# Rotated keys and the first chunk of queries of the context attention, made in the step before

## The chip, the core and the metric

The kernel runs on one core of a Trainium2 chip. The metric is device microseconds of one execution, from the first to the last instruction of the program on that core; lower is better. All data is float32.

## The reference, cut to what matters

The program is a decoder of twelve blocks over a batch of four sequences of 512 tokens with width 128. The block that matters is a small transformer of four layers inside it. Each layer is a self-attention, an attention over a context of 154 tokens and an MLP, each with a residual. Both attentions have 8 heads of 64; the first 32 of the 64 entries of every query and key are rotated by their position.

```python
def attn_block(xq, ctx, Wq, Wk, Wv, Wo, bo, pe_q, pe_k, mask):
    q = (xq @ Wq).reshape(b, n, HEADS, DH).transpose(0, 2, 1, 3)
    k = (ctx @ Wk).reshape(b, j, HEADS, DH).transpose(0, 2, 1, 3)
    v = (ctx @ Wv).reshape(b, j, HEADS, DH).transpose(0, 2, 1, 3)
    q = apply_rope(q * DH ** (-0.5), pe_q)
    k = apply_rope(k, pe_k)
    a = jax.nn.softmax(jnp.einsum('bhid,bhjd->bhij', q, k), axis=-1)
    return jnp.einsum('bhij,bhjd->bhid', a, v).transpose(0, 2, 1, 3).reshape(b, n, INNER) @ Wo + bo
```

In the context attention `ctx` is the same in all four layers, but every layer has weights of its own; the queries come from the running sequence after an RMS norm.

## The kernel before, in words

Two sequences, the lanes, are worked on in one pass, and the program makes two passes. The list of steps goes layer by layer; within a layer the order is self-attention of lane 0, of lane 1, context attention of lane 0, of lane 1, MLP of lane 0, of lane 1. There are thus 4 x 2 x 2 = 16 context attentions, and the step before one is lane 1's self-attention (for lane 0) or lane 0's context attention (for lane 1). Every engine has its own program, written out step after step, and runs it in order; semaphores join them. Each step has one of three sets of semaphores, cleared by SyncE when the step three before is over (`fresh` waits for that).

A context attention (`L1Cross`, lines 1686 to 1688, which only sets `cross` in `L1Attention`, line 1564) begins with a **front**, a table of products that TensorE writes in turn into four PSUM banks (`pe_table`, line 352): the first key chunk k0 (128 x 154), the first query chunk q0 (128 x 512), k1, q1 and two products for the values. A chunk holds two heads. ScalarE copies the values out (line 403). VectorE turns keys and queries with `rope` (line 367): a shuffle of partitions (line 372), a product with the cosines (line 374, or 376 with the queries' scale) and a product of the shuffled part with the sines (line 379); POOL adds the two parts (`rotate`, line 1637). On VectorE the front stands behind the preceding step's residual sum (line 902), and between its two pairs stand two sums of squares and their mean for the next step's norm (lines 447 and 452; line 443 is POOL's power for it).

The rest is `Attention` (line 479). A context attention has four **rounds**, one per chunk, and six iterations; a self-attention has eight rounds, two per chunk. In iteration i TensorE makes the scores of round i (line 576, four banks, each waiting for the exponential or the maximum that read it a round ago), transposes the spread reciprocals of a finished chunk (line 587), transposes the probabilities of round i-1 (line 607) and multiplies those of round i-2 with the values (line 625). VectorE makes the maxima (line 740; line 736 in the self-attention), reciprocals (751), two of four copies of transposed probabilities (655) and the normalised output (762). ScalarE makes the exponentials (708) and the other two copies (653). POOL spreads the reciprocals (671). At the end line 771 makes the output projection.

**Late products** are put into these iterations: `late` maps an iteration to product numbers. TensorE issues them at the end of the iteration (line 1624), into the next of the three PSUM banks that the transposes use in turn; `seq` notes for every use of a bank who empties it, and three uses later TensorE waits for that. VectorE turns a late product at the head of the next iteration, ahead of its maxima, and POOL adds it ahead of its spread. Before the change a context attention has k2, q2 late in iteration 0, k3, q3 in iteration 1, and in iteration 2 "X", the transposes of the next step's normalised input (line 821), which ScalarE copies to `XT` (line 830). A self-attention has its third and fourth pairs late in iterations 1 to 4, and X in 2.

The tile `picked` belongs to other blocks (an earlier mixture of experts and the first block's context attention) and is idle in these four layers.

Of the kernel before, what the change touches and what calls it, by code (L numbers as in the profile page):

```python
# [8 lines left out]
ALU = mybir.AluOpType  # L9
# [4 lines left out]
P = 128  # L14
# [136 lines left out]
class Lane:  # L151


    def __init__(self, sb, n):
        self.X = sb(f"X{n}", [P, NT, P])
# [50 lines left out]
def build(nc, io):  # L206
    ctx = ExitStack()
    with ctx:
# [270 lines left out]
        class Attention:  # L479
# [3 lines left out]
            def __init__(self, heads, dh, nkeys, added=None, causal=False, keys=None, queries=None,  # L483
                         banks=None, split="ADDA", exes=None, late=None, warm=(), turn_first=True):
                self.heads, self.dh, self.nkeys, self.added, self.causal = heads, dh, nkeys, added, causal
                self.keys, self.queries = keys, queries
                self.ctx = nkeys == CTX
                self.kc = CK if self.ctx else P
                self.nch = nkeys // self.kc
                self.slot = {8: 32, 64: 64, P: P}[dh]  # L490
                self.hpc = P // self.slot
                self.chunks = heads // self.hpc
                self.w = 2 if self.ctx else 1
                self.nq = 4 * self.w // self.hpc
# [7 lines left out]
                self.x_done = self.g_done = self.f_done = None  # L502
                self.warm = warm
                self.turn_first = turn_first
                self.late_at = {}
                done = {"A": 0, "D": 0}
                self.also(0)
                self.recip_at = []
                for rd in range(self.rounds + 1):
                    if rd >= 1 and rd % self.rpc == 0:  # L510
                        self.recip_at.append(len(self.seq))
                        done["A"] += 1
                        self.seq.append(("A", done["A"]))
                    self.first.append(len(self.seq))
                    for k in range(4 if rd < self.rounds else 0):
                        done[split[k]] += 1
                        self.seq.append((split[k], done[split[k]]))
                    self.also(rd + 1)

            def also(self, i):  # L520

                for j in self.late.get(i, ()):
                    self.late_at[j] = len(self.seq)
                    self.seq.append((j, 1) if j in ("X", "G", "F") else ("P", 2 * j + 2))

            def late_bank(self, j):
                return self.banks[self.late_at[j] % len(self.banks)]
# [15 lines left out]
            def value(self, h, c):  # L543
                w = self.heads * self.slot
                return V[0:self.kc, c * w + h * self.slot:c * w + (h + 1) * self.slot]

            def out_chunk(self, c):
                return QT[:, c, :]

# [3 lines left out]

            def evacuated(self, eng, r, s):
                e, n = self.seq[s]
                eng.wait_ge({"A": r.turned_act, "D": r.turned_dve, "P": r.evac_dve, "X": self.x_done,
                             "G": self.g_done, "F": self.f_done}[e], n)

            def pe(self, pe, r, ready=(), beside=None, wo=None, fill=None, valued=(), late=None, fill_at=1):
                nb = len(self.banks)  # L560
                for i in range(self.steps):
                    if i == fill_at and fill:
                        fill(pe)
                    if i < self.rounds:
                        rd, c = i, i // self.rpc
                        if rd % self.rpc == 0 and self.queries:
                            pe.wait_ge(*self.queries(c))
                        for lo in range(0, 4, self.hpc):
                            for a in range(self.w):
                                for k in range(lo, lo + self.hpc):  # L570
                                    qts, j = self.item(rd, k)
                                    N = self.width(qts)
                                    if rd >= 1 and a == 0:
                                        pe.wait_ge(r.negmax if self.added else r.exped, 4 * rd + k - 3)
                                    strip = slice(self.slot * j, self.slot * (j + 1))
                                    ins = pe.matmul(S4[k][:, a * N:(a + 1) * N],  # L576
                                                    QT[strip, c, qts[a] * P:(qts[a] + 1) * P],
                                                    self.keys(c)[strip, 0:N], start=True, stop=True)
                                    if a == self.w - 1:
                                        ins.then_inc(r.scores, 1)  # L580
# [983 lines left out]
        class L1Attention(RootMeanSquare):  # L1564
# [5 lines left out]
            def __init__(self, *a):  # L1570
                RootMeanSquare.__init__(self, *a)
                L, w, cross = self.L, self.w, self.cross
                NK = CTX if cross else SEQ
                src = L.CT if cross else L.XT
                kc, nch = (CK, 2) if cross else (P, NT)
                self.NK, self.src = NK, src
                self.order = [(m, c) for c in range(4) for m in "kq"]
                self.att = Attention(8, 64, NK, added=None if cross else (lambda h, qt: L.maskb[:, :]),
                                     keys=lambda c: KT[:, c, 0:NK],
                                     queries=lambda c: (self.r.rotated, 2 * c + 2),  # L1580
                                     late={0: [4, 5], 1: [6, 7], 2: ["X"]} if cross else {1: [4], 2: [5, "X"], 3: [6], 4: [7]})
                ropes = [([self.product(j)], P, self.size(j), "D", "rope", self.dest(j), self.turning(j)) for j in range(4)]
# [17 lines left out]

            def before(self, j):
                if self.cross:
                    return (self.r.rotated, j - 3) if j >= 4 else None
                return (self.r.rotated, j) if j >= 5 else None

            def product(self, j):
# [10 lines left out]
            def late_pe(self, pe, j):  # L1617
                if j == "X":
                    self.nxt.pe_head(pe, self.att.late_bank(j))
                    return  # L1620
                if j == 4:
                    pe.wait_ge(self.r.evac_dve, self.front.d)
                    pe.wait_ge(self.r.evac_act, self.front.a)
                pe.matmul(self.att.late_bank(j)[:, 0:self.size(j)], *self.product(j), start=True, stop=True  # L1624
                          ).then_inc(self.r.proj, 1)

            def late_dve(self, dve, j):
                dve.wait_ge(self.r.proj, self.front.j1 + j - 3)
                rope(dve, self.r, self.att.late_bank(j)[:, 0:self.size(j)], self.dest(j), *self.turning(j))

            def rotate(self, pool, j):
                r, d, part = self.r, self.dest(j), self.part(j)
                pool.wait_ge(r.evac_dve, 2 * j + 2)
                if not self.cross and j >= 2:
# [3 lines left out]

            def pool(self, pool):
                self.fresh(pool)  # L1640
                self.rotate(pool, 0)
                self.rotate(pool, 1)
                self.prev.pool_tail(pool)
                if self.prev.tail_parts == 1:
                    self.nxt.pool_head(pool)
                self.rotate(pool, 2)
                self.rotate(pool, 3)
                if self.prev.tail_parts > 1:
                    self.nxt.pool_head(pool)
                self.att.pool(pool, self.r, self.rotate)  # L1650
# [1 line left out]
            def pe(self, pe):  # L1652
# [3 lines left out]
                pe_table(pe, r, self.front)  # L1656
                self.prev.took(pe)
                self.att.x_done = self.nxt.r.xT
                self.att.pe(pe, r, ready=[(r.evac_act, self.front.a), (r.evac_dve, self.front.d)], wo=self.w("wo"),
                            late=self.late_pe)  # L1660
                self.att.project(pe, r, self.w("wo"), 2, 3)
# [1139 lines left out]
```

## Time and profile before

| | |
|---|---|
| three runs | 4056.41, 4059.58, 4065.5 us; median 4059.58 |
| the profiled execution | 4062.76 us |
| its span, mean granted TensorE clock | 4061.1 us, 0.973 |
| TensorE busy | 3737.5 us, 92% |
| VectorE busy | 2716.3 us, 67% |
| ScalarE busy | 1981.0 us, 49% |
| POOL busy | 1016.3 us, 25% |

The span is the time from the first to the last instruction of the profiled execution; its own time has 1.7 us more. Busy shares are means over twelve blocks with different limits. PE is TensorE, PEld its weight loads, DVE is VectorE, ACT is ScalarE, SP is SyncE. In a timeline each line is a start in us from the span's start, a length, the engine, the line of the program, the operation, output and inputs, and in brackets the idle time before it with the instruction that ended it. Ends of matmuls are modelled, and matmuls overlap; the distance between two starts is the better price.

### The profile page before, as it was taken

To read this page: it belongs to the slowest core of one execution; us is meant where nothing else is said; L and a number is where in the kernel's file an instruction comes from. 1 tells how busy PE (TensorE), PEld (TensorE's weight loads), DVE (VectorE), ACT (ScalarE), POOL (GpSimd) and SP (SyncE) were. 2 spreads that over 40 slices of the span, in tenths; PEclk is the share of its full clock that TensorE was granted. 3 is DMA by queue.
4 is the path that set the end of the run, shared out by engine and by line. 5 is a ranking of instruction groups with operands and counts; after the bars stand their busy time and mean duration, and the time that the engine had idled before them with its cause. 6 is when DMAs were issued, how large, how long until landed. Compare 5 with 4: busy or idle time off the path is not lost. (4 is left out here: it accounts for less than half of the span.)

```text
span 4061.1 us, 70254 instructions
## 1 busy us (share of the span) xinstructions
PE 3737.5 (92%) x22984; PEld 2305.7 (57%) x22984; DVE 2716.3 (67%) x8004; ACT 1981.0 (49%) x5746; POOL 1016.3 (25%) x1109
## 2 busy tenths in 40 slices
PE   6999899999999998999879998999999999989997
PEld 4645446556565664566546444455655656645665
DVE  3787767777767745775347877677777677457663
ACT  1732345555555532675327224455555555317653
POOL 0154323332323201101201553233223232010012
PEclk8999999999999999999979999999999999999998
DMA  2100000000000011010110000000000100200101
GB/s 78 43 18 1 1 24 18 24 18 24 1 35 8 2 51 55 2 69 25 53 40 22 17 1 7 18 18 24 18 24 1 38 4 2 76 30 2 69 24 56
DMA packets 37447, 105.83 MB, mean 26 GB/s; under 512 B 3552, under 2 KB 28640, under 8 KB 33632
## 3 DMA queue, kind: packets, MB, share of 16 engines
q1 hardware_dynamic: 35040, 97.11, 6.8%
q0 software_dynamic: 2048, 4.20, 0.3%
q8 instruction: 194, 3.18, 0.3%
q14 instruction: 165, 1.35, 0.1%
HBM read 92.25 MB, written 9.04 MB: 25 GB/s over the span
## 5 line engine op out<-in xcount | busy, mean ns | idle before, releaser
L625 PE MATMUL ps_O<-wide,V 128*64 128x256 f32 (+4 forms) x5152 | 597.8, 394 | 1.8 <-ACT wide L653 1.8
L708 ACT ACTIVATE EX<-NB,neg 128x154 f32<-128x154 f32 (+3 forms) x768 | 402.6, 530 | 114.9 <-DVE neg L736 114.9
L671 POOL COPY RX<-recips 128x256 f32<-128x256 f32 (+2 forms) x356 | 157.5, 442 | 1113.4 <-DVE recips L751 1109.1
L576 PE MATMUL ps_S<-KT,QT 64*128 64x154 f32 (+7 forms) x1936 | 375.8, 458 | 60.0 <-POOL QT L1637 25.4
L762 DVE TENSOR_TENSOR QT<-ps_O,RS 128x512 f32<-128x512 f32 x212 | 146.6, 691 | 390.3 <-PE ps_O L625 389.7
L655 DVE COPY wide<-ps_P 128x512 f32<-128x512 f32 (+4 forms) x528 | 339.9, 647 | 73.2 <-PE ps_P L607 70.2
L625 PEld LDWEIGHTS ps_O<-wide,V 128*64 128x64 f32 (+4 forms) x5152 | 267.4, 127 | 195.0 <-issue 111.6
L576 PE MATMUL ps_T<-KT,QT 64*128 64x154 f32 (+5 forms) x968 | 323.9, 437 | 3.5 <-ACT EX L708 3.5
L576 PE MATMUL ps_OUT<-KT,QT 64*128 64x154 f32 (+5 forms) x968 | 326.9, 436 | 0.1
L607 PE MATMUL ps_P<-consts,EX 128*128 128x128 f32 (+1 forms) x1956 | 293.2, 286 | 25.1 <-ACT RS L662 11.7
L708 ACT ACTIVATE QT<-NB,neg 128x512 f32<-128x512 f32 (+2 forms) x512 | 311.9, 619 | 0.0
L443 POOL TENSOR_TENSOR small<-small 128x4 f32<-128x4 f32 x112 | 114.0, 1018 | 777.9 <-DVE small L428 615.4
L653 ACT ACTIVATE wide<-ps_P 128x512 f32<-128x512 f32 (+4 forms) x432 | 241.3, 559 | 124.0 <-PE ps_P L607 124.0
L576 PEld LDWEIGHTS ps_S<-KT,QT 64*128 64x128 f32 (+2 forms) x1936 | 160.3, 189 | 248.2 <-issue 158.9
L607 PEld LDWEIGHTS ps_P<-consts,EX 128*128 128x128 f32 (+1 forms) x1956 | 226.7, 149 | 75.2 <-ACT RS L662 19.7
L607 PE MATMUL ps_P<-consts,QT 128*128 128x128 f32 (+1 forms) x1624 | 240.3, 280 | 23.8 <-DVE wide L655 11.1
L607 PEld LDWEIGHTS ps_P<-consts,QT 128*128 128x128 f32 (+1 forms) x1624 | 178.0, 143 | 86.9 <-issue 37.1
L653 ACT ACTIVATE wide<-ps_O 128x512 f32<-128x512 f32 (+2 forms) x280 | 160.1, 572 | 111.6 <-PE ps_O L607 111.5
L576 PEld LDWEIGHTS ps_OUT<-KT,QT 64*128 64x128 f32 (+2 forms) x968 | 157.0, 191 | 81.0 <-issue 68.6
L736 DVE CUSTOM_DVE_ANT_0 NB<-ps_S,maskb 128x512 f32<-128x512 f32 x256 | 165.9, 685 | 40.9 <-PE ps_S L576 40.9
L771 PEld LDWEIGHTS ps_OUT<-weights,QT 128*128 128x128 f32 x1536 | 178.3, 192 | 24.8 <-issue 24.8
L771 PE MATMUL ps_OUT<-weights,QT 128*128 128x128 f32 x1536 | 190.4, 278 | 0.0
(460 smaller groups left out, 8011.6 us busy)
## 6 DMA issues: line engine op xcount, KB each, us to landing
weights<-in_w_dram SPq DMA_DIRECT2D x10, 1664.0 KB, 6.7
weights<-in_w_dram SPq DMA_DIRECT2D x2, 6148.0 KB, 17.2
weights<-in_w5next_dram SPq DMA_DIRECT2D x6, 1664.0 KB, 7.1
weights<-in_w_dram SPq DMA_DIRECT2D x2, 4200.0 KB, 12.4
weights<-in_reltab_dram SPq DMA_DIRECT2D x2, 4096.0 KB, 13.6
weights<-in_w_dram SPq DMA_DIRECT2D x8, 640.0 KB, 3.9
weights<-in_w_dram SPq DMA_DIRECT2D x5, 832.0 KB, 4.5
weights<-in_w_dram SPq DMA_DIRECT2D x2, 2050.0 KB, 7.6
```

The source lines that it names most:

```text
L443: pool.tensor_tensor(small[:, 36:40], small[:, 32:36], small[:, half:half + 4], ALU.pow).then_inc(r.rstd, 1)
L576: ins = pe.matmul(S4[k][:, a * N:(a + 1) * N], QT[strip, c, qts[a] * P:(qts[a] + 1) * P], self.keys(c)[strip, 0:N], start=True, stop=True)
L607: ins = pe.transpose(self.banks[s % nb][0:self.kc, b * P:(b + 1) * P], ex[:, a * N + kc * self.kc:a * N + (kc + 1) * self.kc], ident)
L625: ins = pe.matmul(O1[self.slot * j:self.slot * (j + 1), q0 * P:(q0 + self.nq) * P], self.value(c * self.hpc + j, kc), self.probs(rd, j)[:, ...
L653: eng.activation(dst, src, ACT.Copy).then_inc(r.turned_act, 1)
L655: eng.tensor_copy(dst, src).then_inc(r.turned_dve, 1)
L671: pool.tensor_copy(RX[:, q0 * P:(q0 + self.nq) * P].rearrange("p (n s) -> p n s", s=self.slot), of.unsqueeze(2).broadcast_to([P, self.nq * ...
L708: ins = act.activation(ex[:, a * N:(a + 1) * N], src, ACT.Exp, bias=neg[:, at:at + 1], scale=-1.0 if self.added else 1.0, accum_out=sums[: ...
L736: ins = dve.tensor_tensor_reduce(NB[:, k, a * N:(a + 1) * N], S4[k][:, a * N:(a + 1) * N], self.added(h, qt), -1.0, HUGE, ALU.add, ALU.min ...
L762: dve.tensor_tensor(self.out_chunk(c), O1[:, :], RS[:, c % 2, :], ALU.mult).then_inc(r.av_sb, 1)
L771: ins = pe.matmul(OUT[:, t * P:(t + 1) * P], self.out_chunk(c)[:, t * P:(t + 1) * P], wo[:, c * P:(c + 1) * P], start=(c + t == 0), stop=( ...
```

## The change

All four key chunks of a context attention and its first query chunk are made in the step before it. That step is the host: lane 1's self-attention or lane 0's context attention. K0 is a bank with key chunks 0 and 1 (2 x 154 columns), K1 one with chunks 2 and 3, Q is query chunk 0. A self-attention as host has them late in iterations 5, 6 and 7, a context attention K0 in 1, K1 in 2, Q in 3. VectorE turns two key chunks with one instruction each of 308 columns; POOL adds them in one. The results lie in `picked`, a part for each lane. The context attention's front keeps q1 and the two values, with q2 late in iteration 0 and q3 in 1; its first scores wait for the host's three sums. On POOL its power for the next norm now stands ahead of the sum of q1, where before the sums of k0 and q0 stood ahead of it.

```diff
-                    self.seq.append((j, 1) if j in ("X", "G", "F") else ("P", 2 * j + 2))
+                    self.seq.append((j, 1) if isinstance(j, str) else ("P", 2 * j + 2))
...
             def evacuated(self, eng, r, s):
                 e, n = self.seq[s]
+                if e in self.ahead_done:
+                    eng.wait_ge(*self.ahead_done[e])
+                    return
...
-                                                    QT[strip, c, qts[a] * P:(qts[a] + 1) * P],
+                                                    self.query(c)[strip, qts[a] * P:(qts[a] + 1) * P],
...
-                self.order = [(m, c) for c in range(4) for m in "kq"]
+                self.order = [("q", c) for c in range(1, 4)] if cross else [(m, c) for c in range(4) for m in "kq"]
+                late = {0: [1], 1: [2], 2: ["X"]} if cross else {1: [4], 2: [5, "X"], 3: [6], 4: [7]}
+                n = L.n
+                self.hosts = n == (0 if cross else 1)
+                if self.hosts:
+                    late = ({0: [1], 1: [2, "K0"], 2: ["X", "K1"], 3: ["Q"]} if cross else
+                            {1: [4], 2: [5, "X"], 3: [6], 4: [7], 5: ["K0"], 6: ["K1"], 7: ["Q"]})
+                store = picked[:, :, :].rearrange("p t d -> p (t d)")
+                self.turnedK = store[:, 616 * n:616 * n + 616]
+                self.partsK = [store[:, 1232 + 308 * i:1540 + 308 * i] for i in range(2)]
+                self.turnedQ = store[:, 1848:2360]
+                keys = (lambda c: self.turnedK[:, c * CTX:(c + 1) * CTX]) if cross else (lambda c: KT[:, c, :])
+                queries = ((lambda c: (self.r.rotated, c) if c else (self.r.ready, 3)) if cross else
+                           (lambda c: (self.r.rotated, 2 * c + 2)))
...
+                self.fronts = 1 if cross else 4
...
+            def ahead_pe(self, pe, j, bank):
+
+                r = self.r
+                self.weights(pe)
+                if j == "Q":
+                    pe.wait_ge(r.xT, 1)
+                    pe.matmul(bank[:, :], self.w("wq")[:, 0:P], self.L.XT[:, :], start=True, stop=True).then_inc(r.part, 1)
+                    return
+                for i in range(2):
+                    c = 2 * int(j[1]) + i
+                    ins = pe.matmul(bank[:, i * CTX:(i + 1) * CTX], self.w("wk")[:, c * P:(c + 1) * P], self.L.CT[:, :],
+                                    start=True, stop=True)
+                ins.then_inc(r.part, 1)
+
+            def ahead_dve(self, dve, j, bank):
+                r, n = self.r, {"K0": 0, "K1": 1, "Q": 2}[j]
+                if n == 0:
+                    self.fresh(dve)
+                dve.wait_ge(r.part, n + 1)
+                if j == "Q":
+                    part, to = flatZ, self.turnedQ
+                    dve.stream_shuffle(part, bank[:, :], HALVES).then_inc(r.part_used, 1)
+                    dve.scalar_tensor_tensor(to, bank[:, :], 0.125, K("cos"), ALU.mult, ALU.mult).then_inc(r.part_used, 1)
+                    dve.wait_ge(r.part_used, 2 * n + 1)
+                    dve.tensor_tensor(part, part, sinq[:, :], ALU.mult).then_inc(r.gate, 1)
+                    return
+                part, to = self.partsK[n], self.turnedK[:, 308 * n:308 * n + 308]
+                two = lambda ap: ap.rearrange("p (c k) -> p c k", c=2)
+                every2 = lambda ap: ap[:, 0:CTX].unsqueeze(1).broadcast_to([P, 2, CTX])
+                dve.stream_shuffle(part, bank[:, 0:308], HALVES).then_inc(r.part_used, 1)
+                dve.tensor_tensor(two(to), two(bank[:, 0:308]), every2(K("cos")), ALU.mult).then_inc(r.part_used, 1)
+                dve.wait_ge(r.part_used, 2 * n + 1)
+                dve.tensor_tensor(two(part), two(part), every2(K("sin")), ALU.mult).then_inc(r.gate, 1)
+
+            def ahead_pool(self, pool, j):
...
+                pool.wait_ge(r.part_used, 2 * n + 2)
+                pool.wait_ge(r.gate, n + 1)
+                pool.tensor_tensor(to, to, part, ALU.add).then_inc(r.ready, 1)
...
             def pool(self, pool):
                 self.fresh(pool)
-                self.rotate(pool, 0)
-                self.rotate(pool, 1)
+                if not self.cross:
+                    self.rotate(pool, 0)
+                    self.rotate(pool, 1)
                 self.prev.pool_tail(pool)
                 if self.prev.tail_parts == 1:
                     self.nxt.pool_head(pool)
-                self.rotate(pool, 2)
-                self.rotate(pool, 3)
+                for j in range(0 if self.cross else 2, self.fronts):
+                    self.rotate(pool, j)
```

## Rows read from the trace of the kernel before

**Rows 1.** Section 1 of the page: busy us, share of the span, instructions.
```profile
PE 3737.5 (92%) x22984; PEld 2305.7 (57%) x22984; DVE 2716.3 (67%) x8004; ACT 1981.0 (49%) x5746; POOL 1016.3 (25%) x1109
```

**Rows 2.** Stretches: length; PE, PEld, DVE, ACT, POOL busy us; clock; DMA share; GB/s.
```profile
642.89:679.89 37.00, 37.00 (x268) 23.70 (x265) 22.89 (x59) 20.09 (x50) 7.00 (x9) 1.00 0.00 2
...
696.89:716.89 20.00, 19.90 (x148) 13.01 (x144) 11.98 (x28) 11.77 (x44) 3.57 (x5) 1.00 0.00 1
...
691.89:696.89 5.00, 5.00 (x25) 4.04 (x27) 3.87 (x12) 4.01 (x18) 1.50 (x2) 0.70 0.00 0
...
3388.94:3393.94 5.00, 4.55 (x22) 3.36 (x20) 3.39 (x11) 3.52 (x17) 1.48 (x2) 0.75 0.00 0
```

**Rows 3.** Timeline of TensorE, lane 1's first context attention: start, length, work, [idle before].
```profile
719.04 0.43 PE L361 MATMUL ps_P<-CT,weights 128*128 128x154 f32 x2
719.30 1.02 PE L361 MATMUL ps_P<-XT,weights 128*128 128x512 f32 x2
...
721.28 1.88 PE L361 MATMUL ps_P<-weights,CT 128*77 128x512 f32 x4
724.12 0.79 PE L576 MATMUL ps_S<-KT,QT 64*128 64x154 f32 x8 [0.96 <-POOL QT L1637]
...
725.96 0.53 PE L1624 MATMUL ps_P<-CT,weights 128*128 128x154 f32 x2 [0.52 <-DVE QT L376]
726.33 1.02 PE L1624 MATMUL ps_P<-XT,weights 128*128 128x512 f32 x2
...
730.78 0.66 PE L607 MATMUL ps_O<-consts,EX 128*77 128x128 f32 x4
731.28 1.04 PE L607 MATMUL ps_P<-consts,EX 128*77 128x128 f32 x8
...
734.69 0.79 PE L576 MATMUL ps_S<-KT,QT 64*128 64x154 f32 x8
...
736.27 0.66 PE L587 MATMUL ps_O<-consts,RX 128*128 128x128 f32 x4
```

**Rows 4.** Timeline of VectorE in the same beginning.
```profile
719.85 0.33 DVE L372 STREAM_SHUFFLE NB<-ps_P 128x154 f32<-128x154 f32 x1
...
720.54 0.73 DVE L372 STREAM_SHUFFLE NB<-ps_P 128x512 f32<-128x512 f32 x1
...
722.35 0.29 DVE L447 CUSTOM_DVE_ANT_0 XN<-X 128x128 f32<-128x128 f32 x1
...
722.90 1.11 DVE L452 TENSOR_SCALAR small<-small 128x4 f32<-128x4 f32 x1
...
723.93 0.32 DVE L372 STREAM_SHUFFLE NB<-ps_O 128x154 f32<-128x154 f32 x1
...
726.43 0.85 DVE L740 TENSOR_REDUCE neg<-ps_S 128x2 f32<-128x308 f32 x2
...
735.09 0.33 DVE L372 STREAM_SHUFFLE NB<-ps_P 128x154 f32<-128x154 f32 x1
```

**Rows 5.** Timeline of ScalarE in the same beginning.
```profile
726.93 0.39 ACT L708 ACTIVATE EX<-ps_S,neg 128x154 f32<-128x154 f32 x1 [3.14 <-DVE neg L740]
...
735.00 0.41 ACT L708 ACTIVATE QT<-ps_T,neg 128x154 f32<-128x154 f32 x1
```

**Rows 6.** Timeline of POOL in the same beginning.
```profile
722.58 1.40 POOL L1637 TENSOR_TENSOR QT<-QT,NB 128x512 f32<-128x512 f32 x1 [1.30 <-DVE NB L379]
724.09 1.02 POOL L443 TENSOR_TENSOR small<-small 128x4 f32<-128x4 f32 x1
```

**Rows 7.** Timeline of TensorE, a late query in lane 1's self-attention.
```profile
650.74 1.12 PE L1624 MATMUL ps_P<-XT,weights 128*128 128x512 f32 x2
651.80 1.13 PE L576 MATMUL ps_S<-KT,QT 64*128 64x512 f32 x4
```

**Rows 8.** Lines 452 and 379: instructions, ns min/median/max, first and last start, forms.
```profile
L452 DVE TENSOR_SCALAR small<-small x52: 169/1107/1117, 533.2 to 3474.1; 128x4 f32<-128x4 f32 x52
...
L379 DVE TENSOR_TENSOR wide<-wide,sinq x16: 820/829/836, 546.8 to 3316.1; 128x512 f32<-128x512 f32 x16
```

More of the change, by code:

```diff
@@ L154, in __init__ @@
     def __init__(self, sb, n):
+        self.n = n
         self.X = sb(f"X{n}", [P, NT, P])
@@ L502, in __init__ @@
                 self.x_done = self.g_done = self.f_done = None
+                self.ahead_done = {}
+                self.query0 = None
                 self.warm = warm
@@ L545, in value, with query @@
                 return V[0:self.kc, c * w + h * self.slot:c * w + (h + 1) * self.slot]
+            def query(self, c):
+                return self.query0 if c == 0 and self.query0 is not None else QT[:, c, :]
             def out_chunk(self, c):
@@ L1576, in __init__ @@
                 self.NK, self.src = NK, src
-                self.order = [(m, c) for c in range(4) for m in "kq"]
-                self.att = Attention(8, 64, NK, added=None if cross else (lambda h, qt: L.maskb[:, :]),
[L1579 to L1582, printed above, removed]
+                self.order = [("q", c) for c in range(1, 4)] if cross else [(m, c) for c in range(4) for m in "kq"]
[12 more added lines that the diff above has]
+                           (lambda c: (self.r.rotated, 2 * c + 2)))
+                self.att = Attention(8, 64, NK, added=None if cross else (lambda h, qt: L.maskb[:, :]),
+                                     keys=keys, queries=queries, late=late)
+                if cross:
+                    self.att.query0 = self.turnedQ
+                self.fronts = 1 if cross else 4
+                ropes = [([self.product(j)], P, self.size(j), "D", "rope", self.dest(j), self.turning(j))
+                         for j in range(self.fronts)]
                 values = [([(src[:, c * kc:(c + 1) * kc], w("wv"))], kc, SEQ, "A", "copy",
@@ L1602, in before @@
                 if self.cross:
-                    return (self.r.rotated, j - 3) if j >= 4 else None
+                    return None
                 return (self.r.rotated, j) if j >= 5 else None
@@ L1620, in late_pe @@
                     return
-                if j == 4:
+                if isinstance(j, str):
+                    self.nxt.ahead_pe(pe, j, self.att.late_bank(j))
+                    return
+                if j == self.fronts:
                     pe.wait_ge(self.r.evac_dve, self.front.d)
@@ new lines, in ahead_pool @@
+            def ahead_pool(self, pool, j):
+                r, n = self.r, {"K0": 0, "K1": 1, "Q": 2}[j]
+                if n == 0:
+                    self.fresh(pool)
+                part, to = ((flatZ, self.turnedQ) if j == "Q" else
+                            (self.partsK[n], self.turnedK[:, 308 * n:308 * n + 308]))
+                pool.wait_ge(r.part_used, 2 * n + 2)
+                pool.wait_ge(r.gate, n + 1)
+                pool.tensor_tensor(to, to, part, ALU.add).then_inc(r.ready, 1)
@@ L1627, in late_dve @@
             def late_dve(self, dve, j):
-                dve.wait_ge(self.r.proj, self.front.j1 + j - 3)
+                if isinstance(j, str):
+                    self.nxt.ahead_dve(dve, j, self.att.late_bank(j))
+                    return
+                dve.wait_ge(self.r.proj, self.front.j1 + j - self.fronts + 1)
                 rope(dve, self.r, self.att.late_bank(j)[:, 0:self.size(j)], self.dest(j), *self.turning(j))
             def rotate(self, pool, j):
+                if isinstance(j, str):
+                    self.nxt.ahead_pool(pool, j)
+                    return
@@ L1658, in pe @@
                 self.att.x_done = self.nxt.r.xT
+                if self.hosts:
+                    nr = self.nxt.r
+                    self.att.ahead_done = {"K0": (nr.part_used, 2), "K1": (nr.part_used, 4), "Q": (nr.part_used, 6)}
                 self.att.pe(pe, r, ready=[(r.evac_act, self.front.a), (r.evac_dve, self.front.d)], wo=self.w("wo"),
```

1 line of the change is left out of this document (added).

## The prediction

> **What bounds the kernel now.** I read the page first, for the shares: TensorE is busy for 92% of the span and VectorE for 67% [rows 1]. That does not say which stage is bound by what, so the next view was the table of stretches. It is cut at the sixteen places where an attention over the context begins (four layers, two lanes, two passes). The reader should see two kinds of stretch there. In the 37 us before a lane-0 context attention, the self-attention of lane 1 keeps TensorE busy for 37.00 us; in 20 us of a context attention, from F+17 on, it is busy for 19.90 us (the first two lines of [rows 2]). Work added to TensorE there costs its full length. The beginning is different, and the timelines of one undisturbed beginning show it. I call the start of its products F (719.04). TensorE stands still for 0.96 us until POOL has q0 and for 0.52 us until VectorE has q1, and its first transposes start only at 730.78, F+11.74 [rows 3]. I call that point T0. VectorE meanwhile never pauses: k0, q0, two squares, a mean, k1, q1 stand ahead of the first maximum at 726.43, F+7.39 [rows 4]. So VectorE's order sets this beginning, and TensorE's order sets the rest.
>
> **What the change removes: the beginning.** From 719.85 to the first maximum VectorE works 6.58 us: k0 0.69, q0 1.81, squares 0.55, mean 1.03, k1 with q1 2.50 [rows 4]. Afterwards only q1's turning, the squares and the mean are left. q1's product is now TensorE's first: it starts at F and lasts 1.02 [rows 3], so its shuffle starts near F+1.08 (0.06 for the signal, an estimate), where k0's started at F+0.81. Turning takes 1.81, to F+2.89, and the squares 0.55, to F+3.44.
>
> The mean (line 452) needs a closer look. It takes 1.03 to 1.11 us here, and its end, 723.93, falls just where POOL's sum of q0 ends (722.58 + 1.40 = 723.98) [rows 4, 6]. The same line takes 0.169 us at its shortest [rows 8]. In the changed order POOL first waits for this mean and then adds q1, so it is idle at that moment, and I take 0.17. Bounds: 0.17 and 1.11. The first maximum then starts at F+3.61. The scores that it reads are there: one query product (0.86: 719.30 to 721.28 less a key's 0.26, halved) and two value products (1.88) end at F+2.74, and about 0.6 us of scores later the first bank is full. Gain: 7.39 - 3.61 = 3.78 us.
>
> Does this gain reach T0? The first transposes follow the first maximum by 4.35 us, through the exponentials and the second round's scores that wait for them [rows 3, 5]. One thing could be late instead: q1's sum on POOL. After the mean POOL takes 1.02 for the power and up to 1.40 for the sum [rows 6]: F+6.1, while the exponentials of round 0, moved up, end near F+7.2. It is not last, so T0 comes at F+7.96. After T0 nothing more is won: ScalarE, which starts on round 1 when the first transposes are out, is at its last exponentials until T0+4.6 (735.00 + 0.41), and the third round's scores end at T0+5.49 because of them, before and after [rows 3, 5]. So each of 16 beginnings gives 3.78: **-60.5 us**.
>
> **What it adds: lane 1's self-attention as host (8 times).** TensorE has no idle time there, so all is open. A pair of keys: 0.26 (719.04 to 719.30) and 0.37 (725.96 to 726.33, a late one) = 0.63 [rows 3]; there are two pairs. A late query costs 1.06 (650.74 to 651.80) [rows 7]. The turning on VectorE (three instructions of 308 columns, between the 0.23 and 0.6 us that such instructions take at 154 and 512) stands ahead of a round's maxima, but VectorE has about 14 us free in these 37. The query is the exception: the last round's third group of transposes takes its bank. Shuffle and cosine product take 1.2 and a signal 0.1, the two groups ahead take 1.0 [rows 3, 4]: 0.3 of stall. Sum: 0.63 + 0.63 + 1.06 + 0.3 = 2.62, **+21.0 us**.
>
> **What it adds: lane 0's context attention as host (8 times).** K0: the third round's scores start at T0+3.91 now and last 1.58, held by ScalarE [rows 3, 5]. Then TensorE is through with q3 near T0+2.93 and with K0 near T0+3.56, still ahead of 3.91, so K0's products cost nothing; without that cover they would cost 0.63. But VectorE reaches K0 only after q3. It starts on the late pair at T0+4.31 now (735.09), then needs 1.81 for q3 and about 0.8 for K0's first two instructions, to T0+6.9. The second group of transposes, due near T0+6.45, takes that bank: 0.45 of stall. K1 costs 0.63, Q 1.06, and Q's bank again 0.3. Sum 2.44, **+19.5 us**.
>
> VectorE's own removed and added work in the host nearly cancel. No DMA is added or moved past another; SP's queue is untouched. On POOL, sums of two keys are joined into one, the last sum stands ahead of the last spread of reciprocals, and TensorE needs that spread over 4 us after the query's product; the chain (1.9 turning, 1.3 sum, 0.4 to 0.6 spread) takes 3.6 to 3.8. I cost it at nothing, with little cover: if it is late, the transposes of the last reciprocals wait. The two new waits for cleared semaphores were already waited for by the next step's own transposes, rounds earlier. The new wait of TensorE for the context weights is long satisfied. VectorE's wait for a late product has the next round's maxima queued behind it, but their scores come later in TensorE's order than that product.
>
> **The clock.** In six of the sixteen beginnings the granted clock in the stretch F+12 to F+17 is 0.67 to 0.75 (the last two lines of [rows 2] are the first and the last of the six); in the others it is 1.00. At 0.70 some 3 of the 5 us ran at half clock, at most 1.5 us lost each, 9 us in all; 6 is nearer, as part lay in waits. With fewer and shorter gaps I take back 4; bounds 0 and 9 back, and 10 lost if the other ten fall too. The Trainium skill (TensorE: Matmul & The Clock Gate, "HAM oscillation") says that the clock is halved where gaps between matmuls recur and returns under steady work; by it all six come back and the sum would be 2 to 5 us lower. The trace agrees only in part: ten beginnings with the same gaps kept 1.00.
>
> A second rule speaks against the change. The sine product reads two SBUF tensors; in one form (the self-attention's query) it takes 0.83 us [rows 8], where the turning of a query here takes 1.81 for three instructions, 0.6 each, with ends that overlap by 0.08: 0.68. The Trainium skill (SBUF — State Buffer, "SBUF: two separate sides") says that such a VectorE instruction and a GpSimd one exclude each other for a whole instruction. By it K0's sine product in the context host would wait about 0.6 for POOL's sum of q3; a row shows 0.15, and the exponentials behind it have about that much room, so I leave it out (at most +5).
>
> **Sum.** -60.5 + 21.0 + 19.5 - 4 = -24 us. The profiled execution took 4062.76 (span 4061.1 and 1.7 around it), so 4038.8; the median of the three runs is 3.2 lower, so 4036 us, 0.6% faster. The bound that a measurement of this kernel can tell from no change is 0.2%, 8 us.
>
> **Rivals.** *The mean stays long* (chance 0.14). If line 452 still takes 1.1 us, each beginning loses 0.94 of its gain, 15 us together, and a clock that does not recover another 4: 4055. For it: 1.1 is this line's median. Against it: here its end coincides with the end of a sum on POOL that is moved behind it.
>
> *The hosts hide the work* (0.13). If half of the added products fit into waits that the busy share does not show (TensorE's ends are modelled), 20 us less: 4016; if all, 3996. For it: third-round scores that last 1.58 us instead of 1.3. Against it: the 37.00 of 37.00.
>
> *The hosts become bound by VectorE* (0.08), the slower side. Place: K0's, K1's and Q's turning, about 4.1 us per host, ahead of the maxima of the host's next round. If a round then waits for its maxima, TensorE's added 2.3 us come on top. It decides as soon as a pair of hosts loses more than the 7.6 us that its two beginnings gain, that is with over 1.5 of the 4.1 open in each host. Wholly open it is 2 x (4.1 + 2.3) - 7.6 = +5.2 per pair, +42: 4101. For it: VectorE has no pause in a context attention's first 12 us. Against it: the added pieces come after that stretch, and existing late ropes in the self-attention leave TensorE without a gap.
>
> **How the numbers follow.** The forecast has 0.65, with a range of its own of 4024 to 4050 (0 or 9 from the clock, 0.3 per host either way on the stalls, 5 from the sine product). The range 4012 to 4056 adds the long mean and half of the hidden hosts; it leaves out the slower rival and the wholly hidden hosts. Faster: nearly all of the forecast, the hidden hosts and a third of the long mean, 0.77. Same: the rest of the long mean and some of the forecast, 0.14. Slower: 0.09.
>
> **What would show it.** Right: the first maximum near F+3.6, line 452 near 0.17 us there, T0 near F+8, the last rounds of lane 1's self-attention longer by 2.6 us and still without idle TensorE, lane 0's context attention 1.3 us shorter, lane 1's 3.8. Wrong: a mean of 1.1 us; T0 later than F+9; idle TensorE in a host of over 1 us with a maximum or a spread as releaser; a granted clock under 0.8 in more beginnings than six.

## The result, and the profile after

The changed kernel takes 4042.41 us (median of 6 runs, 4034.85 to 4047.01) where the kernel before takes 4058.24 beside it; the ratio is 0.9956, with a 95% interval of 0.9943 to 0.9968. That is 0.44% faster, 18 us (13 to 23). The forecast was 24 us. The profiled execution of the changed kernel took 4043.43 us, with a span of 4041.8.

The best ruler in both traces is the residual sum that VectorE makes at the end of every attention (line 902, now 911). First the kernel before, then the changed one, first layer: the sums after lane 0's self-attention, lane 1's, lane 0's context attention and lane 1's.

```profile
615.18 0.69 DVE L902 TENSOR_TENSOR X<-ps_OUT,X 128x512 f32<-128x512 f32 x1 [0.68 <-PE ps_OUT L771]
680.10 0.69 DVE L902 TENSOR_TENSOR X<-ps_OUT,X 128x512 f32<-128x512 f32 x1 [0.68 <-PE ps_OUT L771]
719.24 0.69 DVE L902 TENSOR_TENSOR X<-ps_OUT,X 128x512 f32<-128x512 f32 x1 [0.68 <-PE ps_OUT L771]
757.41 0.69 DVE L902 TENSOR_TENSOR X<-ps_OUT,X 128x512 f32<-128x512 f32 x1 [0.68 <-PE ps_OUT L771]
```

```profile
612.51 0.69 DVE L911 TENSOR_TENSOR X<-ps_OUT,X 128x512 f32<-128x512 f32 x1 [0.68 <-PE ps_OUT L780]
680.52 0.69 DVE L911 TENSOR_TENSOR X<-ps_OUT,X 128x512 f32<-128x512 f32 x1 [0.68 <-PE ps_OUT L780]
717.42 0.69 DVE L911 TENSOR_TENSOR X<-ps_OUT,X 128x512 f32<-128x512 f32 x1 [0.68 <-PE ps_OUT L780]
751.69 0.69 DVE L911 TENSOR_TENSOR X<-ps_OUT,X 128x512 f32<-128x512 f32 x1 [0.68 <-PE ps_OUT L780]
```

Their differences are the lengths of lane 1's self-attention and of the two context attentions. In the changed kernel they repeat in all eight layers (four in each pass) within 0.02 us: 68.00, 36.91, 34.27. In the kernel before they are 64.92, 38.17 and 38.17, except in six of the sixteen context attentions, which take 39.00 to 39.63 (680.10 to 719.24 above shows one: 39.14). From the first such sum of a pass to the residual sum of its last MLP (line 1730, now 1811), both passes together, the kernel before takes 1665.0 us and the changed one 1641.9: -23.1. I call this stretch the four layers. The rest of the program is not touched, and took 2396.1 and 2399.9 in these two profiles.

The beginning of lane 1's first context attention, TensorE, in the changed kernel. It answers to [rows 3]:

```profile
717.23 1.02 PE L362 MATMUL ps_P<-XT,weights 128*128 128x512 f32 x2
718.09 1.02 PE L362 MATMUL ps_P<-weights,CT 128*77 128x512 f32 x2
718.94 1.02 PE L362 MATMUL ps_O<-weights,CT 128*77 128x512 f32 x2
719.90 0.79 PE L585 MATMUL ps_S<-picked 64*128 64x154 f32 x8
...
721.14 1.12 PE L1651 MATMUL ps_P<-XT,weights 128*128 128x512 f32 x2
723.21 0.79 PE L585 MATMUL ps_S<-picked,QT 64*128 64x154 f32 x8 [0.94 <-POOL QT L1714]
...
725.08 0.66 PE L616 MATMUL ps_P<-consts,EX 128*77 128x128 f32 x4
...
728.02 0.79 PE L585 MATMUL ps_S<-picked,QT 64*128 64x154 f32 x8
...
730.57 0.65 PE L596 MATMUL ps_P<-consts,RX 128*128 128x128 f32 x4
```

The front is three products, the first scores follow at once, and the first transposes come at F+7.85 (717.23 to 725.08) instead of F+11.74. One wait is left, 0.94 us for POOL's sum of q1. VectorE and POOL in the same beginning, answering to [rows 4] and [rows 6]:

```profile
718.29 0.73 DVE L373 STREAM_SHUFFLE NB<-ps_P 128x512 f32<-128x512 f32 x1
...
720.11 0.28 DVE L448 CUSTOM_DVE_ANT_0 XN<-X 128x128 f32<-128x128 f32 x1
...
720.64 0.17 DVE L453 TENSOR_SCALAR small<-small 128x4 f32<-128x4 f32 x1
720.72 0.86 DVE L749 TENSOR_REDUCE neg<-ps_S 128x2 f32<-128x308 f32 x2
```

```profile
720.89 1.02 POOL L444 TENSOR_TENSOR small<-small 128x4 f32<-128x4 f32 x1 [10.62 <-DVE small L453]
721.88 1.27 POOL L1714 TENSOR_TENSOR QT<-QT,NB 128x512 f32<-128x512 f32 x1
```

The mean (line 453) takes 0.17 us, and the first maximum starts at F+3.49. The hosts show what the gain costs. First the last rounds of lane 1's self-attention, then lane 0's context attention, TensorE:

```profile
655.36 0.79 PE L1664 MATMUL ps_P<-CT,weights 128*128 128x154 f32 x4
656.09 1.13 PE L585 MATMUL ps_S<-KT,QT 64*128 64x512 f32 x4
...
661.81 0.79 PE L1664 MATMUL ps_O<-CT,weights 128*128 128x154 f32 x4
662.53 1.13 PE L585 MATMUL ps_S<-KT,QT 64*128 64x512 f32 x4
...
668.75 1.12 PE L1660 MATMUL ps_O<-XT,weights 128*128 128x512 f32 x2
669.71 1.04 PE L616 MATMUL ps_P<-consts,QT 128*128 128x128 f32 x8
671.28 0.65 PE L616 MATMUL ps_O<-consts,QT 128*128 128x128 f32 x4 [0.53 <-DVE picked L1676]
...
694.15 0.60 PE L616 MATMUL ps_O<-consts,QT 128*77 128x128 f32 x4
695.22 1.10 PE L616 MATMUL ps_P<-consts,QT 128*77 128x128 f32 x8 [0.46 <-DVE picked L1684]
...
707.76 0.66 PE L616 MATMUL ps_P<-consts,QT 128*77 128x128 f32 x4 [0.53 <-DVE picked L1676]
```

A pair of keys costs 0.73 and 0.72, the query 0.96, and the transposes that take its bank wait 0.53 for VectorE. In the context attention K0's bank costs 0.46 and the query's again 0.53.

### The profile page after: what moved, and what is told of

Read it like the earlier page. It is cut to its first block, busy times and chain, and to the rows that moved or that the text cites. A ratio compares the mean times of both kernels' runs of the same rounds, so it can differ in the third digit from the quotient of the medians.

```text
span 4041.8 us, 70078 instructions
## 1 busy us (share of the span) xinstructions
PE 3725.7 (92%) x22984; PEld 2295.6 (57%) x22984; DVE 2701.0 (67%) x7876; ACT 1981.8 (49%) x5746; POOL 1006.7 (25%) x1077
## 4 chain that ended last, share of the span: by engine, by line
PE 36%; DVE 7%; ACT 4%; issue 2%; POOL 1%; DMA 0%; POOLq 0%; DVEq 0%; ACTq 0%; SPq 0%
PE ps_O L634 6%; PE ps_P L616 4%; PE ps_S L585 3%; PE ps_OUT L780 2%; PE ps_O L616 2%; PE ps_OUT L585 2%; ACT EX L717 1%; PE ps_P L362 1%; PE ps_P L1341 1%; PE ps_P L596 1%; PE ps_S L1341 1%; ACT QT L717 1%; PE ps_P L1651 1%; PE ps_T L585 1%; PE ps_O L362 1%
## 5 line engine op out<-in xcount | busy, mean ns | idle before, releaser
L662 ACT ACTIVATE wide<-ps_P 77x512 f32<-77x512 f32 (+4 forms) x496 | 279.6, 564 | 180.9 <-PE ps_P L616 180.9
L664 DVE COPY wide<-ps_P 128x512 f32<-128x512 f32 (+3 forms) x496 | 319.4, 645 | 49.3 <-PE ps_P L616 48.0
L585 PE MATMUL ps_S<-KT,QT 64*128 64x512 f32 (+6 forms) x1424 | 315.7, 507 | 32.7 <-DVE neg L745 17.5
L616 PE MATMUL ps_P<-consts,EX 128*128 128x128 f32 (+1 forms) x2052 | 303.7, 283 | 25.3 <-ACT RS L671 11.7
L585 PE MATMUL ps_OUT<-KT,QT 64*128 64x512 f32 (+4 forms) x712 | 275.7, 481 | 0.1
L585 PE MATMUL ps_T<-KT,QT 64*128 64x512 f32 (+4 forms) x712 | 275.1, 482 | 0.0
L585 PEld LDWEIGHTS ps_S<-KT,QT 64*128 64x128 f32 (+1 forms) x1424 | 118.8, 190 | 172.3 <-issue 111.9
L671 ACT ACTIVATE RS<-ps_P 128x512 f32<-128x512 f32 x150 | 89.6, 597 | 252.0 <-PE ps_P L596 252.0
L780 PEld LDWEIGHTS ps_OUT<-weights,QT 128*128 128x128 f32 x1536 | 178.3, 192 | 24.8 <-issue 24.8
L585 PEld LDWEIGHTS ps_OUT<-KT,QT 64*128 64x128 f32 (+1 forms) x712 | 118.8, 192 | 78.3 <-issue 68.6
```

What stands on the lines that cost most here:

```text
L585: ins = pe.matmul(S4[k][:, a * N:(a + 1) * N], self.query(c)[strip, qts[a] * P:(qts[a] + 1) * P], self.keys(c)[strip, 0:N], start=True, st ...
L616: ins = pe.transpose(self.banks[s % nb][0:self.kc, b * P:(b + 1) * P], ex[:, a * N + kc * self.kc:a * N + (kc + 1) * self.kc], ident)
L662: eng.activation(dst, src, ACT.Copy).then_inc(r.turned_act, 1)
L664: eng.tensor_copy(dst, src).then_inc(r.turned_dve, 1)
L671: act.activation(RS[:, c % 2, :], bank[:, :], ACT.Copy).then_inc(r.turned_act, 1)
L780: ins = pe.matmul(OUT[:, t * P:(t + 1) * P], self.out_chunk(c)[:, t * P:(t + 1) * P], wo[:, c * P:(c + 1) * P], start=(c + t == 0), stop=( ...
```

## The experiments

The lengths below are the spacings of the residual sums without a fall of the clock; "fallen" counts the context attentions, of sixteen, whose granted clock in the 5 us from T0 on is below 0.85; in all the others it is 1.00.

| kernel | self-attention, lane 1 | context, lane 0 | context, lane 1 | fallen | ratio to before (95%) |
|---|---|---|---|---|---|
| before | 64.92 | 38.17 | 38.17 | 6 | |
| changed | 68.00 | 36.91 | 34.27 | 0 | 0.9956 (0.9943 to 0.9968) |
| sum first | 68.00 | 37.84 | 35.18 | 11 | 1.0005 (0.9996 to 1.0015) |
| keys only | 66.37 | 37.40 | 36.20 | 0 | 0.9968 (0.9956 to 0.9980) |
| one host | 68.00 | 34.24 | 38.16 | 4 | one run: 4057.81 us |
| score bank | 67.45 | 36.23 | 34.24 | 0 | 0.9908 (0.9892 to 0.9925) |
| key first | 68.00 | 36.84 | 34.27 | 0 | one run: 4038.07 us |
| both | 67.45 | 36.16 | 34.24 | 0 | 0.9917 (0.9902 to 0.9932) |
| gap filled | 64.93 | 38.18 | 38.18 | 5 | 1.0006 (0.9995 to 1.0017) |
| scores held | 64.93 | 38.74 | all fallen | 15 | 1.0073 (1.0057 to 1.0089) |
| before again | 64.93 | 38.17 | 38.18 | 6 | one run: 4067.47 us |
| changed again | 68.00 | 36.91 | 34.27 | 0 | 0.9955 (0.9942 to 0.9969) |

**Sum first**, the rival of the long mean.

```diff
-                if not self.cross:
-                    self.rotate(pool, 0)
-                    self.rotate(pool, 1)
+                for j in range(1 if self.cross else 2):
+                    self.rotate(pool, j)
                 self.prev.pool_tail(pool)
...
-                for j in range(0 if self.cross else 2, self.fronts):
+                for j in range(1 if self.cross else 2, self.fronts):
```

> The changed kernel, but on POOL the sum of q1 again stands ahead of the power for the next norm. Theory: the long mean of the kernel before was VectorE waiting for POOL's sum, so the mean beside the sum of q1 goes from 0.17 back to about 1 us, the first maximum and T0 come 0.8 to 0.9 us later, and the spacing of the residual sums becomes 68.0 (lane 1's self-attention), 37.8 and 35.1 (context attentions; 36.91 and 34.27 in the changed kernel): +14 us in all. Rival: the length of the mean has nothing to do with POOL; it stays at 0.17, the spacings stay, and q1, whose sum is ready 1 us earlier, even ends TensorE's wait before the second round's scores without the time moving.

VectorE, then POOL, in lane 1's first context attention of this kernel:

```profile
723.46 1.12 DVE L453 TENSOR_SCALAR small<-small 128x4 f32<-128x4 f32 x1
724.49 0.85 DVE L749 TENSOR_REDUCE neg<-ps_S 128x2 f32<-128x308 f32 x2
```

```profile
723.14 1.40 POOL L1714 TENSOR_TENSOR QT<-QT,NB 128x512 f32<-128x512 f32 x1 [10.05 <-DVE NB L380]
```

The mean of 128 x 4 numbers is 1.12 us long again and ends at 724.58, with POOL's sum (724.54). Both context attentions grow by 0.93 and 0.91, as the theory said: 15 us. By the ratios the time grew by 20, because the falls of the clock came back as well, in eleven of sixteen (four of them, all in lane 1, lost only 0.2 to 0.3 us). In the profiles the four layers grew by 24.8 us, 14.7 from the spacings and 10.1 from the falls. So the order of two instructions on POOL is worth the whole gain: the prediction's rival of the long mean is real and its price is right, and the changed kernel escapes it by that order alone. The moved products without the order bring nothing that the time shows (1.0005; the three spacings sum to 141.02 against 141.26). The order without the moved products was not tried.

**Keys only**, the first query back in the front.

```diff
-                self.order = [("q", c) for c in range(1, 4)] if cross else ...
+                self.order = [("q", c) for c in range(4)] if cross else ...
-                    late = ({0: [1], 1: [2, "K0"], 2: ["X", "K1"], 3: ["Q"]} if cross else
-                            {1: [4], 2: [5, "X"], 3: [6], 4: [7], 5: ["K0"], 6: ["K1"], 7: ["Q"]})
+                    late = ({0: [2], 1: [3, "K0"], 2: ["X", "K1"]} if cross else
+                            {1: [4], 2: [5, "X"], 3: [6], 4: [7], 5: ["K0"], 6: ["K1"]})
-                self.fronts = 1 if cross else 4
+                self.fronts = 2 if cross else 4
```

> The changed kernel with only the keys made ahead; the first query chunk is back in the front. Theory: VectorE's order sets the beginning, so the first maximum comes one query turning (1.8 us) later, and the host gets back the query's 0.96 us on TensorE and the 0.53 us stall on its bank. Spacings 66.5, 37.3 and 36.1 instead of 68.00, 36.91 and 34.27: the time 5 to 7 us above the changed kernel, 11 us under the kernel before. Rival: a host pays as much for the query as the beginning gains from it; then the sum of the three spacings is the changed kernel's 139.2 or less.

On POOL the sum of q0 stands ahead of the power for the next norm here, and that of q1 behind it; the mean still takes 0.17 us, as the sum of q0 is over when it starts. The sum of the three spacings is 139.97 against 139.18: eight times 0.79 is 6.3 us, as expected. A lane-1 beginning loses 1.93 without the query, and the self-attention gets 1.63 back. The query alone is a thin bargain (0.79 a layer); the keys bring most.

**One host.**

```diff
+                ahead = self.ahead = cross and n == 0
-                self.hosts = n == (0 if cross else 1)
+                self.hosts = not cross and n == 1
```

(and `ahead` in the place of `cross` wherever the front of before differs)

> Only lane 1's self-attention is a host: lane 0's context attention gets its keys and query ahead, and lane 1's keeps the front of before. Theory: the beginning gives 3.8 to 3.9 us in either lane and a host pays 2.6 to 3.1, independent of each other: spacings 68.0, 34.3 and 38.2, sum 140.5. Rival: lane 0's beginning gains less than lane 1's (it follows a busier step): then its spacing is 35 or more although it is no host now.

Gain and price are separate: without being a host lane 0's context attention is 34.24, so a beginning gains 3.93, and being a host costs it 36.91 - 34.24 = 2.67. Here too four of the eight beginnings with the old front fell (lane 1 had one fall in the kernel before), none of the eight with the new one.

**Score bank**, the late query kept out of the banks of the transposes.

```diff
             def also(self, i):
                 for j in self.late.get(i, ()):
+                    if j == "Q":
+                        continue
...
-                return self.banks[self.late_at[j] % len(self.banks)]
+                return S4[0] if j == "Q" else self.banks[self.late_at[j] % len(self.banks)]
...
+                        if j == "Q":
+                            pe.wait_ge(r.negmax if self.added else r.exped, 4 * self.rounds - 3)
-                        if self.late_at[j] >= nb:
+                        elif self.late_at[j] >= nb:
```

> The changed kernel with the late query written into the first score bank, which is free by then, instead of a bank of the transposes. Theory: the 0.53 us idle time of TensorE in each host's last round is the wait for that bank, and nothing else is late there: spacings 67.5, 36.4 and 34.27, 8 us less than the changed kernel. Rival: VectorE, which turns the query ahead of the last round's copies, is late next, and TensorE waits for a copy instead: spacings as in the changed kernel, within 0.1.

TensorE in the last round of lane 1's first self-attention, without the wait:

```profile
672.54 1.12 PE L1664 MATMUL ps_S<-XT,weights 128*128 128x512 f32 x2
673.50 0.60 PE L618 MATMUL ps_O<-consts,QT 128*128 128x128 f32 x4
673.94 1.04 PE L618 MATMUL ps_P<-consts,QT 128*128 128x128 f32 x8
674.81 0.63 PE L618 MATMUL ps_O<-consts,QT 128*128 128x128 f32 x4
675.38 1.95 PE L636 MATMUL ps_O<-wide,V 128*64 128x256 f32 x16
```

-0.55 and -0.68 per layer: the wait was for the bank, and no other wait took its place. (Lane 0's context attention gains 0.15 more than its wait of 0.53; why stays open.) This version beats both kernels, by 0.92% and about 0.5%. From the first to the last residual sum it takes 1631.8 us, 10.1 less than the changed kernel; its median is 19 us lower. In the profiles the rest came outside the four layers (2390.2 against 2399.9), where the time differs from run to run.

**Key first**, and **both**.

```diff
-                    late = ({0: [1], 1: [2, "K0"], 2: ["X", "K1"], 3: ["Q"]} if cross else
+                    late = ({0: [1], 1: ["K0", 2], 2: ["X", "K1"], 3: ["Q"]} if cross else
```

> The changed kernel with K0 ahead of q3 in lane 0's context attention (on TensorE, VectorE and POOL alike). Theory: K0's sine product takes 1.05 us instead of 0.47 because POOL's sum of q3 runs then; ahead of q3 it takes 0.47, the third round's first maximum comes 0.6 us earlier, but the exponentials had room, so only the stall on K0's bank shrinks, from 0.46 to 0.2 or 0.3: spacing 36.7 instead of 36.91. Rival: the blocked VectorE is on the path; then the spacing falls by 0.6 or more, to 36.3.

> The changed kernel with both: the late query in the first score bank and K0 ahead of q3. Theory: the two add up: spacings 67.5, 36.1 to 36.2 and 34.27, sum 137.9 instead of 139.18, 10 us less than the changed kernel, 27 us less than the kernel before. Rival: they share a wait, and the sum is that of the score bank alone (138.1).

K0's sine product (line 1686) on VectorE in the changed kernel, POOL's sum of q3 beside it there, and the sine product on VectorE in key first.

```profile
695.08 1.05 DVE L1686 TENSOR_TENSOR picked<-picked,consts 128x308 f32<-128x308 f32 x1
```

```profile
694.52 1.27 POOL L1714 TENSOR_TENSOR QT<-QT,NB 128x512 f32<-128x512 f32 x1 [5.22 <-DVE NB L380]
```

```profile
698.45 0.47 DVE L1686 TENSOR_TENSOR picked<-picked,consts 128x308 f32<-128x308 f32 x1
```

VectorE gets its 0.58 us back, and the time gains 0.07 a layer, where the theory said 0.2 and its rival 0.6. The block was real, and taking it away did not give its length back. The stall on K0's bank did not shrink as I expected: TensorE now waits 0.43 for q3 in that place, and 0.19 earlier. With these two new waits the run does not show what the block alone had cost. Both together are 67.45, 36.16, 34.24: they add up, -1.33 a layer, 1631.1 us, and can't be told from the score bank alone in time.

**Gap filled** and **scores held**, on the kernel before, for the falls of the clock.

```diff
                 self.prev.took(pe)
+                if self.cross:
+                    idle(pe, S[0])
```

```diff
+                                    if self.hold and rd == 1 and a == 0 and k == 0:
+                                        pe.wait_ge(r.exped, 4)
                                     if rd >= 1 and a == 0:
...
+                self.att.hold = cross
```

> The kernel before with one matmul of 512 columns, whose result nobody reads, put into the 0.96 us in which TensorE waits for q0 at the start of a context attention. Theory: the clock falls in some of the sixteen beginnings because of these gaps; with the first one filled none or at most two fall, every beginning of lane 0 and 1 is 38.17 long, and the time is 5 to 6 us less. Rival: the falls have another cause, or the later two gaps suffice; then four to eight of the sixteen still fall, and the time is that of the kernel before.

> The kernel before, with the second round's scores of a context attention held until all four exponentials of the first round are done (one more wait of TensorE). In the kernels with falls of the clock (before, gap filled, sum first) these scores start early and then drip out between the exponentials over 2.8 us; in those without (changed, keys only) they take 1.9. Theory: the falls come from the dripping scores; held, the scores are dense, T0 is 0.4 to 0.6 us later in all sixteen beginnings (spacings 38.6 to 38.8), and at most two of the sixteen fall. Rival: it is the sum of TensorE's idle time that counts; the holding makes one longer gap, and six or more fall, to 39.5 and above.

Both theories fell. Filling the first gap left five falls and the time unchanged. Holding the scores made one long gap, and fifteen of sixteen fell. TensorE in a lane-0 beginning of scores held, and the stretch after it (start and end, length, then the busy time of PE, PEld, DVE, ACT and POOL, the granted clock of 0.71, a mean of stretches at 2.4 and at 1.2 GHz, and the DMA share):

```profile
689.44 1.02 PE L1628 MATMUL ps_P<-XT,weights 128*128 128x512 f32 x2
693.22 1.06 PE L579 MATMUL ps_S<-KT,QT 64*128 64x154 f32 x8 [2.76 <-ACT EX L711]
...
695.24 1.14 PE L610 MATMUL ps_O<-consts,EX 128*77 128x128 f32 x4
```

```profile
694.15:699.15 5.00, 4.54 (x29) 3.87 (x27) 3.33 (x9) 2.73 (x14) 1.54 (x2) 0.71 0.02 3
```

What goes along with the falls is how late the first transposes follow the start of the late query's product. In beginnings without a fall it is 3.94 us in the changed kernel and 4.04 in keys only: none fell. 4.45 in the kernel before and in gap filled: six and five. 4.87 in sum first: eleven. 5.03 in scores held: fifteen (the 5.80 of the lines above already has a fall in it). The sum of TensorE's idle time from F to T0, the rival of scores held, does not go along with them: it is 1.26 us in sum first and 1.55 in gap filled, but 2.08 in keys only, where none fell. TensorE's two longest waits in a lane-1 beginning of keys only:

```profile
719.85 0.79 PE L585 MATMUL ps_S<-picked,QT 64*128 64x154 f32 x8 [0.94 <-POOL QT L1712]
...
723.27 0.80 PE L585 MATMUL ps_S<-picked,QT 64*128 64x154 f32 x8 [1.05 <-POOL QT L1712]
```

**Before again** and **changed again**, unedited.

> The kernel before once more, for the clock alone. Theory: the undisturbed spacings repeat within 0.05 us (64.92, 38.17, 38.17), and again some four to eight of the sixteen beginnings have a fallen clock and are 0.8 to 1.5 us longer, but not the same ones. Rival: the same six fall, so their place decides.

> The changed kernel once more, to see what repeats. Theory: the three spacings repeat within 0.05 us (68.00, 36.91, 34.27) with no fallen clock in the sixteen beginnings, and the ratio to the kernel before is 0.994 to 0.996: 17 us from the spacings and 6 to 8 from the clock, as the time outside the four layers differs at random from run to run. Rival: the time outside is really longer in the changed kernel (it was 3.9 us longer in the first profile), and the ratio stays at 0.996 or above.

The spacings repeat. Six beginnings fell again in the kernel before, five of them the same (lane 0 in the first, fourth, fifth, sixth and eighth layer of the two passes): the rival is nearer than the theory, and place seems to matter more than chance. The new one, lane 0 in the second layer, lost 0.59 us, less than the 0.8 that the theory gave as the least. The changed kernel's four layers took 1641.9 both times. The time outside them was 2393.9 here against 2399.9, and 2400.9 in before again against 2396.1, so nothing shows that the 3.9 us of the first pair was a property of the change; over all profiles it lay between 2389.7 and 2402.5.

## Why the prediction was right, and where its terms missed

- **The beginning.** Forecast 3.78 for each; the trace shows 3.90 in lane 1 (38.17 to 34.27), and T0 at F+7.85 where F+7.96 was forecast. Its parts hold: the first maximum at F+3.49 (forecast 3.61), the mean at 0.17, and the third round's scores ending 5.49 us after T0 (725.08 to 730.57), just as before. The mean's step was worth 0.9 us in each beginning, 15 us in all, and sum first shows what it would have cost.
- **The self-attention as host.** Forecast 2.62, measured 3.08. The work and the wait were the right ones, and two terms were too small: by the spacings the two pairs of keys cost 1.45 (64.92 to 66.37 in keys only), not 1.26, and the wait for the query's bank 0.55 (67.45 in score bank to 68.00), not 0.3. The query's own cost is what is left, 1.08, where 1.06 was forecast. Over eight hosts the miss is 3.7 us.
- **The context attention as host.** Forecast 2.44, measured 2.67. K0's products cost nothing, as said: the third round's scores again end 5.49 after T0, with or without them. Its bank cost 0.46 (forecast 0.45), the query's 0.53 (0.3). Over eight hosts the miss is 1.8 us.
- **The clock.** Forecast 4 back, bounds 0 and 9. The six fallen context attentions were together 6.4 us longer than 38.17 each, and none falls now: 6.4 back. The amount lies within the bounds; the reason, fewer and shorter gaps, is not what the kernels show: keys only keeps 2.08 us of idle time in each beginning, the longest gap 1.05, and none fell, while gap filled has 1.55, the longest gap 0.62, and five fell. The Trainium skill (TensorE: Matmul & The Clock Gate, "HAM oscillation" and the section behind it, "A second HAM failure mode: psum-queue depth-cycling") says that recurring gaps between matmuls make the clock fall to half and return. By that rule all six would come back, and the count in the changed kernel agrees; keys only and gap filled do not, so here the measurement decides. Why the falls are gone stays open.
- **The sine product.** I left it out at no more than 5 us. The Trainium skill (SBUF — State Buffer, "SBUF: two separate sides") says that a VectorE instruction with two SBUF inputs and a GpSimd one that reads SBUF exclude each other, and the trace agrees: 1.05 instead of 0.47. The 0.58 us is what the rule gave (0.6), not the 0.15 of the prediction's row. Key first takes it away and gains 0.07 a layer, 0.6 us in all, so leaving it out did no harm that these runs show.
- **The sum.** Spacings: eight times (3.08 - 1.26 - 3.90) = -16.6, with the clock -23, against -20 and -4. That the four layers came so near the forecast of -24 is partly luck: the hosts took 5.5 us more than forecast, the beginnings gave 2.2 more and the clock 2.4 more. The measured 18 us (13 to 23) is 6 us under the forecast. In the two profiles 3.9 us of the gain is lost outside the four layers; why the medians, too, show less than the four layers stays open. The rival of hidden hosts found no support, as the hosts cost more than forecast and not less. Nor did VectorE as the bound: the idle time of TensorE that a host adds is a wait for a bank each time (0.46 and 0.53 us).

## What to carry to other kernels

Work moved ahead of a stage pays its full length if its new place is saturated; the gain is what stood in front of the first dependent instruction, so add up that queue and not the work moved. A late product also takes a bank, and whoever uses the bank next waits for its evacuation: look for a buffer that is free by then. Where two engines exclude each other, the order of two instructions on one of them can be worth the whole change.

## What the runs showed of the hardware that was not expected

The mean (line 453), an instruction on 128 x 4 numbers, takes 0.17 us with POOL idle and 1.12 beside a POOL sum of 128 x 512. The granted clock's falls in a beginning do not look random: five of six places repeat in two executions of the kernel before, and their number goes from 0 to 15 of 16 as the first transposes come later. What decides in a single beginning stays open; a kernel that lengthens this stretch in small steps was not tried.
